# The last five phases of a four-layer kernel made into one phase

### What does this kernel compute?

```python
# end of the attention layer, per token
h = layernorm(x)                       # "in"
f = layernorm(h + z) * gamma + beta    # "mid"
x = x + layernorm(f)                   # "out"
# mixture of experts, per token
n = layernorm(x)
s = sigmoid(n @ gate_kernel) + gate_bias          # 16 experts in 4 groups
s = s * (group of the expert is in the 2 groups whose two best scores sum highest)
w = s * (rank of s among the 16 is under 4);  w = 2.5 * w / sum(w)
y = sum over 16 experts of  w_e * ((silu(n @ wg_e) * (n @ wu_e)) @ wd_e)
y = y + the same without w_e for the two halves of a shared expert
x = x + layernorm(y)
```

### What was edited?

The five functions go, and one function `moe` replaces them. The chunk is now the outer loop, and the 18 experts the inner one. All 18 experts' split weights stay in SBUF; they are loaded, cast (ScalarE) and split (GpSimd for even ones, VectorE for odd ones) during the opening and the first chunk. The shared expert's halves come first. The routing weight is multiplied onto the gate before the down product, by GpSimd, from a row that comes back from DRAM spread over all partitions; all 18 down products of a chunk accumulate in one PSUM tile `O`, and ScalarE copies it out once a chunk. The other stages are cut into parts, each laid into one of the 18 steps: `first` (end of the attention layer) for the chunk two ahead, `second` (norm, transpose, gate, routing) for the next chunk, `post` (last norm, sum, store) for the chunk before. Their norms are scaled on ScalarE instead of VectorE. `gate` and `inter` now have one buffer each, where they had two. The bodies removed are those printed above; in the diff each `...` leaves lines out, and empty lines are dropped.

```diff
--- before.py
+++ after.py
...
-def attention_out(nc, sem, X, a, z_dram):
-def normed_transposed(nc, sem, X, nT, halves, ident, name):
-def route(nc, sem, nT, combine, a):
-def experts(nc, sem, halves, Y, combine, a):
-def experts_out(nc, sem, X, Y, a):
...
+BEGUN, PLACED = 8, 13
+IN_FIRST = {2 * k + 4: (k,) for k in range(7)}
+IN_SECOND = {1: (7,), 3: (8,)}
+IN_STATE = {0: (9,), 1: (10,), **{k: (k + 9,) for k in range(2, 9)}}
...
+def moe_chunks(eng, state, first, second, post, rest, placed_at=2):
+    def opening():
+        for k in range(NX):
+            first(k, 0)
+        for k in range(BEGUN):
+            second(k, 0, 0)
+        for k in range(NX):
+            state(k, 0, 0)
+            if k == 1:
+                rest(1, 0)
+                for q in range(BEGUN, PLACED):
+                    second(q, 0, 0)
+                for q in range(NX // 2):
+                    first(q, 1)
+            if k == placed_at:
+                for q in range(PLACED, NX):
+                    second(q, 0, 0)
+            if 2 <= k < 5:
+                for q in range(NX // 2 + 3 * (k - 2), NX // 2 + 3 * (k - 1)):
+                    first(q, 1)
+            elif k >= 5:
+                for q in range(NX * (k - 5) // (NX - 5), NX * (k - 4) // (NX - 5)):
+                    second(q, 1, 1)
+                    first(q, 2)
+            if k != 1:
+                rest(k, 0)
+    def chunk(i, b, seconds=True, firsts=True):
+        for k in range(NX):
+            state(k, i, b)
+            post(k, i - 1)
+            if seconds:
+                second(k, i + 1, 1 - b)
+            if firsts:
+                first(k, i + 2)
+            rest(k, i)
+    opening()
+    with eng.Fori(0, NCH // 2 - 2) as j:
+        chunk(2 * j + 1, 1)
+        chunk(2 * j + 2, 0)
+    chunk(NCH - 3, 1)
+    chunk(NCH - 2, 0, firsts=False)
+    chunk(NCH - 1, 1, seconds=False, firsts=False)
+    for k in range(-1, NX):
+        post(k, NCH - 1)
...
+class Scaling:
...
+    def power(self, pool, c, read):
+        pool.wait_ge(self.mv_ready, c + 1)
+        wait_past(pool, read, c)
+        own = Order(pool, self.own, c * 3)
+        own.done(self.nc.gpsimd.tensor_tensor(self.var[:], self.mv[:, :, 1], self.eps[:], ALU.add))
+        own.done(self.nc.gpsimd.tensor_tensor(self.rstd[:], self.var[:], self.half[:], ALU.pow))
...
+    def scale(self, act, c, out, src):
+        act.wait_ge(self.ready, c + 1)
+        self.nc.scalar.copy(self.begun[:], self.shift[:, 0:1])
+        for t in range(TPC):
+            last = self.nc.scalar.activation(out(t), src(t), ACT.Identity, bias=self.shift[:, t:t + 1],
+                                             scale=self.rstd[:, t:t + 1])
+        return last
...
+def moe(nc, sem, X, ident, a, z_dram, cw_dram):
...
+        w_part = {x: sb(f"w_{x}", [P, NX, 3, DM], F32R) for x in ("high", "low")}
+        half_part = {x: sb(f"n_{x}", [P, 2, KD, CH], F32R) for x in ("high", "low")}
+        inter_part = {x: sb(f"inter_{x}", [P, 2, CH], F32R) for x in ("high", "low")}
+        gate, inter = sb("gate", [P, CH]), sb("inter", [P, CH])
+        cw = sb("cw", [P, NCW, CH])
...
+        def load_w(eng, k):
+            if k < NX:
+                if k >= 2:
+                    eng.wait_ge(w_split[k % 2], k // 2)
+                eng.dma_start(stage[k % 2], a["moe_w"][:, k]).then_inc(w_ready[k % 2], 16)
...
+                    if k >= NS_E:
+                        n = routed_step(k, i)
+                        if k == NS_E:
+                            sp.wait_ge(cw_stored, 16 * (i + 1))
+                        else:
+                            wait_past(sp, weighted, n - NCW + 1)
+                        sp.dma_start(cw[:, (k - NS_E) % NCW], cw_dram[b, k - NS_E].partition_broadcast(P)
+                                     ).then_inc(cw_ready[(k - NS_E) % NCW], 16)
...
+            @block.gpsimd
+            def _(pool):
...
+                def state(k, i, b):
+                    if k >= NS_E:
+                        n, slot = routed_step(k, i), (k - NS_E) % NCW
+                        pool.wait_ge(cw_ready[slot], (i * (NE // NCW) + (k - NS_E) // NCW + 1) * 16)
+                        pool.wait_ge(silu_ready, step(k, i) + 1)
+                        nc.gpsimd.tensor_tensor(gate[:], gate[:], cw[:, slot], ALU.mult).then_inc(weighted, 1)
+                    if isinstance(i, int) and i == 0:
+                        for q in IN_STATE.get(k, ()):
+                            split(q)
...
+            @block.scalar
+            def _(act):
...
+                def high(k):
+                    act.wait_ge(w_ready[k % 2], 16 * (k // 2 + 1))
+                    nc.scalar.copy(w_part["high"][:, k], stage[k % 2]).then_inc(w_high, 1)
+                    if k > 0:
+                        load_w(act, k + 1)
+                def state(k, i, b):
+                    s = step(k, i)
+                    act.wait_ge(gu_ps, s + 1)
+                    wait_past(act, inter_ready, s)
+                    nc.scalar.activation(gate[:], G[k % 2][:], ACT.Silu).then_inc(silu_ready, 1)
+                    if isinstance(i, int) and i == 0:
+                        for q in IN_STATE.get(k, ()):
+                            high(q)
+                def split(k, i):
+                    s = step(k, i)
+                    act.wait_ge(inter_ready, s + 1)
+                    wait_past(act, added, s - 1)
+                    nc.scalar.copy(inter_part["high"][:, k % 2], inter[:]).then_inc(inter_high, 1)
+                def first(k, c):
+                    if isinstance(c, int) and c == 0:
+                        for q in IN_FIRST.get(k, ()):
+                            high(q)
+                    if k == 3:
+                        wait_past(act, x_ready, c)
+                        norms["in"].scale(act, c, lambda t: e[:, t, :], lambda t: X[:, tok(c, t), :]).then_inc(e_ready, 1)
+                    elif k == 6:
+                        norms["mid"].scale(act, c, lambda t: e[:, t, :], lambda t: e[:, t, :]).then_inc(mid_ready, 1)
+                    elif k == 15:
+                        norms["out"].scale(act, c, lambda t: e[:, t, :], lambda t: e[:, t, :]).then_inc(o_ready, 1)
...
+                def post(k, c):
+                    if k == 1:
+                        act.wait_ge(added, step(NX, c))
+                        act.wait_ge(w_split[0], NX // 2)
+                        wait_past(act, x_done, c)
+                        for t in range(TPC):
+                            last = nc.scalar.copy(y[:, t, :], O[:, t, :])
+                        last.then_inc(y_copied, 1)
+                    elif k == 5:
+                        norms["y"].scale(act, c, lambda t: y[:, t, :], lambda t: y[:, t, :]).then_inc(y_scaled, 1)
+                moe_chunks(act, state, first, second, post, split)
...
+            @block.vector
+            def _(dve):
...
+                def state(k, i, b):
+                    n = step(k, i)
+                    wait_past(dve, inter_split, n)
+                    if k >= NS_E:
+                        dve.wait_ge(weighted, routed_step(k, i) + 1)
+                    else:
+                        dve.wait_ge(silu_ready, n + 1)
+                    nc.vector.tensor_tensor(inter[:], gate[:], U[k % 2][:], ALU.mult).then_inc(inter_ready, 1)
+                    dve.wait_ge(inter_ready, n + 1)
+                    dve.wait_ge(inter_high, n + 1)
+                    wait_past(dve, added, n - 1)
+                    nc.vector.tensor_tensor(inter_part["low"][:, k % 2], inter[:], inter_part["high"][:, k % 2].bitcast(F32),
+                                            ALU.subtract).then_inc(inter_split, 1)
+                    if isinstance(i, int) and i == 0:
+                        for q in IN_STATE.get(k, ()):
+                            split(q)
...
+                def sum_z(c):
+                    dve.wait_ge(e_ready, c + 1)
+                    dve.wait_ge(z_ready, 16 * (c + 1))
+                    nc.vector.tensor_tensor(e[:], e[:], z[:], ALU.add).then_inc(sum_ready, 1)
+                def low_n(c, b):
+                    dve.wait_ge(nT_ready, c + 1)
+                    for q in range(KD):
+                        last = nc.vector.tensor_tensor(half_part["low"][:, b, q, :], S[:, q, :],
+                                                       half_part["high"][:, b, q, :].bitcast(F32), ALU.subtract)
+                    last.then_inc(n_split, 1)
+                tt = nc.vector.tensor_tensor
+                own = None
...
+                def route(part, c):
...
+                        placed(rank, beats)
+                    else:
+                        own.done(nc.vector.tensor_scalar(rank[:], rank[:], float(TOP_K), None, ALU.is_lt))
+                        own.done(tt(score[:], score[:], rank[:], ALU.mult))
+                        own.done(nc.vector.tensor_reduce(total[:].rearrange("p t o -> p (t o)"), score[:], AX.X, ALU.add))
```

(155 more changed lines are left out.)

419 lines of the change are left out of this document (190 added, 229 removed).

### What does the profiler show before the change?

One profiled execution on the slowest core, in us unless ns is written; L12 is line 12 of the kernel. 1 busy time (PEld: TensorE's weight loads), 2 busy tenths in 40 slices (PEclk: granted clock), 3 DMA queues, 4 the chain that ended last, 5 costly groups with the idle time before them and its releaser, 6 DMA issues. The chain is left out here.

```text
span 5431.7 us, 85998 instructions
## 1 busy us (share of the span) xinstructions
PE 4541.3 (84%) x21122; PEld 2150.0 (40%) x21122; DVE 4667.5 (86%) x8374; ACT 3537.0 (65%) x8394; POOL 1330.9 (25%) x1850
## 2 busy tenths in 40 slices
PE   6888888686887999898998989989899980399995
PEld 2333333254752333333333333333333320278885
DVE  5999999955567999999999999999999978667777
ACT  4555555322435999999999999999999980123331
POOL 3666666722001111111111111111111114110000
PEclk8999999998897999999999999999999995599998
DMA  3444444410022001100111101100110001000000
GB/s 124 132 130 129 133 131 132 130 45 18 1 69 48 9 7 15 15 13 4 15 15 13 15 4 15 15 13 3 15 15 13 3 3 35 1 21 12 12 9 31
DMA packets 187916, 211.75 MB, mean 39 GB/s; under 512 B 81363, under 2 KB 117718, under 8 KB 184038
## 3 DMA queue, kind: packets, MB, share of 16 engines
q1 hardware_dynamic: 186774, 206.88, 14.8%
q10 hardware_dynamic: 720, 0.05, 0.0%
HBM read 185.37 MB, written 21.50 MB: 38 GB/s over the span
## 5 line engine op out<-in xcount | busy, mean ns | idle before, releaser
L1441 DVE TENSOR_REDUCE a_neg_c<-a_S 128x1 f32<-128x512 f32 x4096 | 2493.7, 681 | 59.0 <-PE a_S L1491 52.0
L1415 ACT ACTIVATE a_S<-a_S,a_neg_c 128x512 f32<-128x512 f32 (+3 forms) x2304 | 1522.4, 665 | 102.4 <-DVE a_neg_c L1441 98.8
L1491 PE MATMUL a_S<-a_k,a_q 96*128 96x512 bf16 x4096 | 1297.3, 396 | 226.9 <-ACT a_S L1415 159.9
L1425 ACT ACTIVATE a_prob<-a_B 128x512 f32<-128x512 f32 (+3 forms) x2304 | 1318.0, 600 | 151.7 <-PE a_B L1505 150.4
L1505 PE MATMUL a_B<-a_q,a_k 99*128 99x512 bf16 (+3 forms) x2304 | 799.7, 369 | 63.0 <-ACT a_prob L1425 42.2
L1491 PEld LDWEIGHTS a_S<-a_k,a_q 96*128 96x128 bf16 x4096 | 346.5, 99 | 1123.3 <-ACT a_S L1415 881.5
L400 DVE TENSOR_TENSOR_SCAN m_h<-m_dA,m_h_end,m_dBx 128x512 f32<-128x512 f32 x512 | 625.6, 1264 | 31.9 <-PE m_Y L499 18.6
L1377 POOL TENSOR_TENSOR a_prob<-a_prob,a_keep 128x128 f32<-128x128 f32 x512 | 228.2, 456 | 1723.6 <-ACT a_prob L1425 1719.6
L253 POOL TENSOR_TENSOR m_h<-m_h,m_crep 128x1024 f32<-128x1024 f32 x256 | 603.1, 2356 | 37.8 <-POOL m_h_end L249 1.9
L499 PE MATMUL m_Y<-m_h,ident 128*128 128x512 f32 x1024 | 504.6, 627 | 101.2 <-POOL m_h L253 101.1
L1415 ACT ACTIVATION_READ_ACCUMULATOR a_S<-a_S,a_neg_c 128x1 f32 x2304 | 563.7, 245 | 0.0
(11 more groups left out here) (298 smaller groups left out, 6122.4 us busy)
## 6 DMA issues: line engine op xcount, KB each, us to landing
m_brep<-bc_states SPq DMA_DIRECT2D x256, 256.0 KB, 3.2
m_crep<-bc_states SPq DMA_DIRECT2D x256, 256.0 KB, 3.2
parts<-p_parts SPq DMA_DIRECT2D x48, 256.0 KB, 2.6
a_q<-parts SPq DMA_DIRECT2D x96, 128.0 KB, 6.3
a_k<-parts SPq DMA_DIRECT2D x96, 128.0 KB, 7.0
X<-in_L_attn_x SPq DMA_DIRECT2D x4, 1024.0 KB, 10.6
tail_x<-in_x_tiles SPq DMA_DIRECT2D x8, 512.0 KB, 3.7
z<-a_z SPq DMA_DIRECT2D x16, 256.0 KB, 4.5
```

What stands on the lines that cost most here:

```text
L1415: nc.scalar.activation(ps, ps, ACT.Exp, bias=neg_c[:, b, i, c:c + 1], accum_out=sums_c[:, b, i, c:c + 1]).then_inc(low_summed, 1)
L1425: nc.scalar.activation(prob[:, x % RING, 0:w], ring_bank("block", x)[:, 0:w], ACT.Exp).then_inc(prob_ready, 1)
L1441: nc.vector.tensor_reduce(neg_c[:, b, i, c:c + 1], S[S_BANK[x]][:], AX.X, ALU.max, negate=True).then_inc(unit_max, 1)
L1491: nc.tensor.matmul(S[S_BANK[x]][:], q[0:QK_ROWS, b, i * P:(i + 1) * P], k[0:QK_ROWS, b, c * KC:(c + 1) * KC], start=True, stop=True).then_ ...
```

### How fast was the old version?

| what | us |
|---|---|
| three runs: median (lowest to highest) | 5435.5 (5428.85 to 5436.71) |
| the profiled execution: its time, its span | 5433.41, 5431.7 |
| TensorE matmuls busy over the span | 4541.3 (84%) |
| VectorE busy | 4667.5 (86%) |
| ScalarE busy | 3537.0 (65%) |
| GpSimd busy | 1330.9 (25%) |
| mean granted TensorE clock, share of full speed | 0.926 |

### What was predicted before the run?

Only the expert stage was taken as TensorE-bound, with VectorE chains setting the time around it. 640 + 60 + 25 + 15 + 25 = 765 us instead of 941.7, so 5258 us, range 5220 to 5310.

### Faster or slower?

The edit saved 3.2% of the run time.

The kernel went from a median of 5432.2 us (four runs, 5417.0 to 5436.7) to 5257.3 us (four runs, 5251.2 to 5264.6): 174.9 us less, a ratio of 0.9683 with a 95% interval of 0.9660 to 0.9707. The profiled execution has a span of 5249.5 us.

A forecast was written before the change was run, and what follows sets the result against it.

The forecast's parts named there:

- 267.0 us ahead of the experts and 51.7 us behind them: Stages before and after the experts: VectorE chains set the time, TensorE nearly idle at clock 0.50; most would be hidden.
- TensorE's work: Whole new phase: unchanged expert matmuls plus transposes, gate products, routing-weight transposes and clearing O, 640 us of TensorE.
- 22 + 5: TensorE's non-expert work: transposes and gate products some 22 us at full clock, transposing routing weights and clearing O about 5.
- The opening to the first expert product: Start of the new phase: first chunk's norms, transposes and seven to nine weight splits stay exposed, 60 us.
- The first chunk's surplus: First chunk: its routing, with weights through DRAM before step 2, plus the remaining splits stay exposed, 25 us.
- Waits of TensorE in the later chunks: Seven later chunks: VectorE's routing exceeds 4.26 us in several successive steps, 3.5 us of stall each, 25 us.
- The ending: End of the kernel: the last norm and store stay exposed, 15 us.
- The way to be slower: Expert steps: single gate and inter buffers serialise chain and side work, 6.2 us a step, near 5487 us; slower 0.02.
- GpSimd's product: GpSimd's new product in each of 128 steps: half as wide as the 2.34 us one, so about 1.17 us.
- the loss of 238.1 us of adds as room on VectorE: VectorE: loses 238.1 us of weighted adds, takes on less than the outer stages' 201.0 and 37.2 us, so has room.

### Why was the prediction right, and where its terms were off?

The forecast was 5258 us, and 5257.3 us was measured, closer than the terms of the sum were; the time within the changed stretch was forecast as 765 us in place of 941.7 and read as 766.5.

**The main cause.** The prediction said that 267.0 us ahead of the experts and 51.7 us behind them, in which VectorE chains ran with TensorE idle, would be hidden under expert matmuls. That is what happened, and it is the main cause of the gain. In the changed kernel TensorE is nearly idle only for 46 us of opening and 12.8 us of ending. With the same instructions run between the chunks' experts and not inside their steps the kernel took 5527.7 us, 270 us more than the changed kernel and 1.85% slower than before. So laying the stages into the steps carries the whole gain; the rewritten stages between the chunks carry none.

**The sum, term by term.** The terms are compared with the trace of after.

- TensorE's work, forecast as 640 us. A middle chunk takes 84.8 us with 3.7 us of waits, so 81.1 us of work, 649 us for eight. The forecast was 9 us too low. Beside its 18 expert steps (18 x 4.26 us) a chunk has 4.4 us of other work, 35 us in all, where the prediction had 22 + 5. The 22 us for transposes and gate products were about right: they are busy 2.9 us a chunk, 23 in all. Transposing the routing weights and clearing the sum are busy 1.2 us a chunk, 10 in all, where the prediction had 5.
- The opening to the first expert product, forecast as 60 us: 46.0 us. In the timeline the weight casts and splits stand mostly in the waits of the norm chain.
- The first chunk's surplus, forecast as 25 us: 38 us. From the first clearing of the sum (4539.7 us) to the second (4662.5 us) it is 122.8 us, where a middle chunk takes 84.8. TensorE waits for 34.0 us of it: 15.2 us for the first routed expert, 6.7 us for the ranking before that, 4.2 us for the next chunk's norm, and shorter ones. The rest is 88.8 us of work where a middle chunk has 81.1, with the granted clock at 0.71 in the 41.4 us up to the end of the long wait and 0.94 in the next 91.1. The prediction put this term down to the routing, whose weights go through DRAM, and the remaining weight splits. TensorE waited for no split. The long wait has another main cause: ScalarE copied the transposed routing weights 13 us after TensorE had made them, as two norms of the next chunk stood before the copy, and from the copy to GpSimd's product, the trip through DRAM in it, only 5.7 us pass. With the routing placed ahead of these norms the wait for it fell to 2.68 us, but a wait of 16.3 us came a step later and the time stayed at 5262.6 us. The wait goes with the nine parts of the next chunk's attention end that stand in one step.
- Waits of TensorE in the later chunks, forecast as 3.5 us each: 3.7 us in a middle chunk. The reason given was VectorE's routing, which exceeds a step. That is shown for a part: with the ranking left out a middle chunk went from 84.8 to 82.6 us and the kernel to 5240.6 us, and four chunks' waits from 14.8 to 9.3 us. The rest, also waits for VectorE's product of gate and up, was not taken apart.
- The ending, forecast as 15 us: 12.8 us.

So the sum came out to the microsecond by luck, through misses that cancel: 14 us too much for the opening against 13 us too little for the first chunk, and 9 us too little for TensorE's work against about as much too much for the ending and for the last chunks, which hardly wait (81.5 us for the seventh).

**The way to be slower** that the prediction named was that the chain of silu, GpSimd's product, product of gate and up, cast and subtraction runs in series in each step, as `gate` and `inter` have one buffer each, at 6.2 us a step. It did not occur: a middle chunk took 84.8 us, 4.7 us a step. Nor does the gate buffer cause the waits that are left: with it freed as soon as GpSimd had read it, the kernel took 5249.9 us with waits of 18.7 us in four chunks, no fewer than 14.8. GpSimd's product took 1.34 us in the mean and not the 1.17 that the prediction had from half the width, which stayed hidden.

**A reason that was too simple.** The prediction counted the loss of 238.1 us of adds as room on VectorE, and what VectorE takes on as less than the 238 us of its outer stages. It took on as much: over the new phase VectorE is busy 442.5 us, 203.2 of them in products and subtractions, which leaves 239.3 us. And room alone does not set the time. With the adds back on VectorE (one PSUM tile for the down products, the routing weights and GpSimd's product left out) the kernel took 5384.7 us, and with the same adds placed a little later in VectorE's order 5517.4 us, with VectorE busy for 77 and 76 us of a chunk of 102 and 120 us. TensorE waited for the adds, some 15 us a chunk in the first and 30 in the second. They cost because they stand in the loop between one down product and the next as long as there is one PSUM tile. Accumulating there takes VectorE's reading out of that loop. The kernel before had two such tiles, and in it TensorE waited for no add. So what the accumulation gives over the kernel before is that one tile is enough, which leaves PSUM space for the tile `S` of the other stages; this last is read from the two layouts, and no run had the adds with two tiles beside the other stages.

### What carries over to other kernels?

Where one engine is bound in one stage and idle in the stages around it, cut those stages into parts and lay them into the steps of the bound stage, one chunk ahead; then ask of each part whether its engine still reaches the next step's link in time, not only whether its total fits. Spread the parts that hand over between engines over as many steps as they have handovers, in the first chunk too: packed into one step they stopped the whole pipeline for 15 to 16 us at both of the places tried, while the spread itself was not tried in the first chunk. An accumulation in PSUM is worth more than the instructions that it saves, if there is only one tile and those stood between two matmuls.

### What did the runs show of the hardware?

A wide VectorE instruction with both inputs in SBUF took about twice as long when it began during a GpSimd product. The timeline of after, in a middle chunk:

```profile
4688.82 2.40 POOL L1827 TENSOR_TENSOR x_e<-x_e,x_gamma 128x1024 f32<-128x1024 f32 x1
4688.89 0.69 DVE L1928 TENSOR_TENSOR x_inter<-x_gate,x_U 128x512 f32<-128x512 f32 x1 [3.61 <-POOL x_gate L1810]
...
4699.84 1.35 POOL L1810 TENSOR_TENSOR x_gate<-x_gate,x_cw 128x512 f32<-128x512 f32 x1 [3.70 <-ACT x_gate L1861]
4699.96 2.33 DVE L2003 TENSOR_TENSOR x_S<-x_score 128x1024 f32<-128x1024 f32 x1
4702.20 1.21 DVE L2004 TENSOR_TENSOR x_ties<-x_score 128x1024 f32<-128x1024 f32 x1
4703.53 0.69 DVE L1928 TENSOR_TENSOR x_inter<-x_gate,x_U 128x512 f32<-128x512 f32 x1
```

The comparison that began 0.12 us into GpSimd's product took 2.33 us, and the one of the same width behind it 1.21 us; 1.35 - 0.12 + 1.21 = 2.44 is close to 2.33, as if it had waited for GpSimd to end. In the run with the adds on VectorE at the beginning of a step, which has no GpSimd product of gate and weights, the first comparison took 1.226 us in the median of eight, and in the changed kernel 2.309 us. A comparison of 128x64 went from 0.224 to 1.845 us in the median. The Trainium skill states in "SBUF — State Buffer", section "Who interferes with whom", that a VectorE instruction with two SBUF inputs contends with a GpSimd instruction that reads SBUF, and that one with at most one SBUF input, outside the two-port modes, does not. This case's trace agrees: the product of gate and up, with one input in PSUM, took 0.69 us also where it began 0.07 us into a GpSimd product of 2.40 us (the first two rows), and stayed at 0.684 us in the mean, where it was 0.687 before.

GpSimd's share of this is in the waits: it lengthens VectorE's routing by about 1.1 us for each wide instruction that it meets so. That it makes a part of the 3.7 us a chunk was not measured by itself.
